# Gate and up products of both feed-forwards: weights stationary, tokens moving, in an adaLN block of scan and experts

## The chip, the cores and the metric

One core of one Trainium2 chip. The metric is the device time of one execution in microseconds (us), the median of three runs.

## What is computed

`x` is 2 batches of 2048 tokens of 256 numbers. The block adds a gated selective scan (layer norm, projection to 96 channels, convolution of 3 taps, scan with 16 states, projection back) and then a gated feed-forward. The change touches the feed-forward alone. Cut to that:

```python
h = layernorm(x) * (1 + cb) + sb                      # 4096 tokens x 256
logits = h @ router_w.T                               # 8 experts, top 1
shared = silu(h @ shared_gate_w) * (h @ shared_up_w) @ shared_down_w        # 256 -> 512 -> 256
xr = h * sigmoid(top logit)                           # for the expert chosen
gate, up = split(xr @ gate_up_proj[e])                # 256 -> 2 x 512
routed = (up * silu(gate)) @ down_proj[e]             # 512 -> 256
x = x + gb * (shared + routed)
```

## The kernel before

A tile is 128 tokens (`P`); there are 32 (`NT`). Every float32 product of a feed-forward is made of bfloat16 parts: an operand is a high part plus a low part, and three matmuls (high x high, high x low, low x high) are summed in PSUM. `KD` = 2 and `KF` = 4 are the numbers of 128-wide pieces of the 256 and of the 512 inner columns.

**Three stages.** (1) Four chunks of 24 slots walk through the scan (`walk(slot, ...)`). Each slot is a scan on VectorE (DVE, L1219) with its work on GpSimd, ScalarE and TensorE; into the slots of a chunk the shared feed-forward of the chunk before is laid, one tile each three slots (`ffn_slot`, offsets `IN_T`, `GATE`, `UP`, `HID`, `HID_T`, `HID_HI`, `HID_LO`, `DOWN`, `RES`). 19 tiles are done there. (2) `end_step(s)`: the other 13 tiles of the shared feed-forward, one each step, with the routing (`routing`: one-hot rows, counts, row ids) on DVE beside them. When the row ids are there, GpSimd starts gathering rows. (3) `step5(s)`: 39 expert tiles (`RT`), each of 128 gathered rows of one expert, whose number `e` is read from memory into a register; the last two end steps are interleaved with the first expert steps (`JOIN`).

**An expert step on TensorE before** (`step5`, L1908 to L1945): two transposes of the gathered rows into bank 2 (`transposes`, L1655); `value_load` of `e` (L1917); `product` for gate and up (L1669 to L1671), where the 128 tokens of `hT` are the stationary operand and 512 columns of weights move, so that the result has tokens on partitions; four float32 transposes of the finished product `av` into bank 6 (`a_transposes`, L1676); `value_load` again (L1938); and `product` for the down projection, with `aT` stationary and 256 columns of weights moving. The steps are a pipeline: in step s TensorE does the gate and up of tile s-1, the transposes of tile s-2 and the down product of tile s-3.

The address of an expert's weights depends on the register:

```python
def part(e, k, lo, n):
    return WRb[:, bass.ds(e * 6 * PW + k * PW + lo, n)]
```

so ahead of each matmul with a new address TensorE's sequencer executes one fused register operation (FUSED_REGOPS in the trace). In the group of three matmuls of `product` there are two addresses, `wh(k)` (used twice) and `wl(k)`.

**The other engines.** ScalarE: copy of bank 2 to `hT` high (L997), silu of the gate (L1000), copy of bank 6 to `aT` high (L1003). DVE: low parts (L1480, L1488), product with the up bank into `av` (L1485), scaling and residual (L1492, L1496, L1499). GpSimd: gathers (L633, L640) and scatters (L650); each scatter waits for the landing of the one before. In `end_step` the same roles are at L967, L970, L976 (ScalarE) and L1434, L1458, L1459, L1465, L1469 (DVE).

Of the kernel before, what the change touches and what calls it, by code (L numbers as in the profile page):

```python
# [11 lines left out]
P = 128  # L12
# [23 lines left out]
IN_T, IN_HI, IN_LO, GATE, UP, TANH, HID, HID_T, HID_HI, HID_LO, DOWN, RES = 0, 1, 2, 2, 3, 3, 4, 5, 6, 7, 7, 8  # L36
# [63 lines left out]
def adaln_block(nc, x, lnw, lnb, inW, convw, convb, xW, dtW, dtb, alog, dpar, outW, rW, guW, dnW,  # L100
                sgW, suW, sdW, cond, wmod, consts, selc, out):
    ctx = ExitStack()
    with ctx:
# [114 lines left out]
        def Hflat(t0, n):  # L218
# [21 lines left out]
                 "wo woe wos oh rk pos smx stn sco hs3 xe rt8 lg8 ht5 htv5 gu5 sg5 a5 at5 atv5 y5 yv5 yb5 ysd0 ysd1").split() + [f"xt{i}" for i in range(NBUF)] + [f"xg{i}" for i in range(NBUF)] + [f"cs{i}" for i in range(NCS)] + "pi pv gg atl htl atl5 htl5 rin0 rin1 gat whi wlo wst0 wst1 wrl".split()  # L240
# [112 lines left out]
        def wgu(W, k, half):  # L353
            return W[:, k * 2 * FF + half * FF:k * 2 * FF + (half + 1) * FF]

# [316 lines left out]
        def _(act):  # L672
# [185 lines left out]
            def ffn_slot(f, j):  # L858
# [3 lines left out]
                if (u := tile_at(f, j, HID_HI)) is not None:  # L862
                    act.wait_ge(S["atp"], q + u + 1)
                    nc.scalar.activation(flat(aT[:, u % 2, 0, :, :]), PS[:, 6, :], ACT.Copy).then_inc(S["atv"], 1)
# [99 lines left out]
            def end_step(s):  # L964
                if (q := FIRST_END + s) < Q3:
                    act.wait_ge(S["ht"], q + 1)
                    nc.scalar.activation(flat(hT[:, q % 2, 0, :, :]), PS[:, 2, 0:D], ACT.Copy).then_inc(S["htv"], 1)  # L967
# [6 lines left out]
                if (q := FIRST_END + s - 2) < NT:  # L974
                    act.wait_ge(S["atp"], q + 1)
                    nc.scalar.activation(flat(aT[:, q % 2, 0, :, :]), PS[:, 6, :], ACT.Copy).then_inc(S["atv"], 1)  # L976
# [36 lines left out]
        def _(v):  # L1013
# [240 lines left out]
            def ffn_slot(f, j):  # L1254
# [3 lines left out]
                if (u := tile_at(f, j, HID)) is not None:  # L1258
# [8 lines left out]
                    V.tensor_tensor(av[:, p, :], av[:, p, :], PS[:, 4, :], ALU.mult).then_inc(S["a"], 1)  # L1267
# [156 lines left out]
            def end_step(s):  # L1424
# [5 lines left out]
                if s == 8:  # L1430
                    score_end(NC - 1)
                if (q := FIRST_END + s) < Q3:
# [16 lines left out]
                if (q := FIRST_END + s - 1) < NT:  # L1449
# [9 lines left out]
                    V.tensor_tensor(av[:, p, :], av[:, p, :], PS[:, gate_bank(q), :], ALU.mult).then_inc(S["a"], 1)  # L1459
# [3 lines left out]
                if (q := FIRST_END + s - 2) < NT:  # L1463
                    v.wait_ge(S["atv"], q + 1)
                    V.tensor_tensor(flat(aT[:, q % 2, 1, :, :]), PS[:, 6, :], flat(aT[:, q % 2, 0, :, :]),  # L1465
                                    ALU.subtract).then_inc(S["atl"], 1)
                if s >= 1 and (q := FIRST_END + s - 3) < NT:
                    v.wait_ge(S["y3"], q + 1)
                    V.tensor_tensor(Rt(q // U, q % U), Rt(q // U, q % U), PS[:, 3, 0:D], ALU.add).then_inc(S["r3"], 1)  # L1469
# [7 lines left out]
            def step5(s):  # L1477
                if s < RT:
# [3 lines left out]
                if 1 <= s <= RT:  # L1482
                    p = (s - 1) % 2
                    v.wait_ge(S["sg5"], s)
                    V.tensor_tensor(av[:, p, :], sg[:, p, :], PS[:, bank5(s - 1) + 1, :], ALU.mult).then_inc(S["a5"], 1)  # L1485
                if 2 <= s <= RT + 1:
                    v.wait_ge(S["atv5"], s - 1)
                    V.tensor_tensor(flat(aT[:, s % 2, 1, :, :]), PS[:, 6, :], flat(aT[:, s % 2, 0, :, :]),  # L1488
                                    ALU.subtract).then_inc(S["atl5"], 1)
                if s >= 3:  # L1490
# [8 lines left out]
                    V.tensor_tensor(yb[:, t % 2, :], yb[:, t % 2, :], H[:, NBUF + t % NBUF, :], ALU.add).then_inc(S["yb5"], 1)  # L1499

# [8 lines left out]
        def _(pe):  # L1509
# [175 lines left out]
            def ffn_slot(c, f, n, j):  # L1685
# [6 lines left out]
                if (u := tile_at(f, j, UP)) is not None:  # L1692
# [6 lines left out]
                    product(PS[:, 5, :], KD, hT[:, u % 2], lambda k: wgu(WSh, k, 1), lambda k: wgu(WSl, k, 1)) \  # L1699
# [7 lines left out]
                if (u := tile_at(f, j, GATE)) is not None:  # L1707
                    pe.wait_ge(S["htv"], q + u + 1)
                    if there(f, u - 1):
                        pe.wait_ge(S["a"], q + u)  # L1710
                    product(PS[:, 4, :], KD, hT[:, u % 2], lambda k: wgu(WSh, k, 0), lambda k: wgu(WSl, k, 0),
                            (S["htl"], q + u + 1)).then_inc(S["gg"], 1)
                if (u := tile_at(f, j, HID_T)) is not None:
                    pe.wait_ge(S["a"], q + u + 1)
                    if there(f, u - 1):
                        pe.wait_ge(S["atl"], q + u)
                    a_transposes(u % 2, "atp")
# [133 lines left out]
            def end_step(s):  # L1851
# [15 lines left out]
                if (q := FIRST_END + s - 1) < NT:  # L1867
# [6 lines left out]
                    if s >= 1:  # L1874
                        product(PS[:, gate_bank(q), :], KD, hT_of(q), lambda k: wgu(WSh, k, 0), lambda k: wgu(WSl, k, 0)) \
                            .then_inc(S["gg"], 1)
# [118 lines left out]
```

## Time and profile before

| what | us |
|---|---|
| median of three runs (732.55 to 734.06) | 733.49 |
| the profiled execution, its own time | 732.33 |
| its span, first to last instruction | 730.5 |
| scan stage with 19 shared tiles | to about 450 |
| end steps | about 450 to 537 |
| expert steps, first to last gate/up product | 540.6 to 714.3 |

The span is what the trace covers; some 1.8 us of the execution's own time lie around it. The profile counts an engine as busy while an instruction runs; TensorE's matmuls overlap, so the distance between starts, not the length of one, is what a matmul costs. "PE" is TensorE's matmuls, "PEld" its weight loads, "PEldq" instructions of its sequencer, DVE VectorE, ACT ScalarE, POOL GpSimd.

### The profile page before, as it was taken

The numbers are of one execution on the slowest core, as the hardware profiler recorded it, in microseconds if no ns is written. First come the engines' busy times: TensorE is split into PE (matmuls) and PEld (weight loads), VectorE is DVE, ScalarE is ACT, GpSimd is POOL, SyncE is SP. The second block draws the span as 40 slices with busy tenths as digits, with TensorE's granted clock in tenths as the row PEclk, the third lists the DMA queues.
The fourth block names the chain that finished last, engine by engine and source line by source line (L and its number), as shares of the span: only waits on it lengthen the run. The fifth ranks groups of instructions, "written<-read, shape, count | busy, mean of one in ns | idle before, by whom it ended". The sixth has DMA issues, their size and how long they took to land.

```text
span 730.5 us, 11091 instructions
## 1 busy us (share of the span) xinstructions
PE 599.8 (82%) x3232; PEld 351.3 (48%) x3232; DVE 553.3 (76%) x1099; ACT 336.9 (46%) x706; POOL 430.9 (59%) x436
## 2 busy tenths in 40 slices
PE   3775668866867689995889889899789999999994
PEld 1532434433322244542445445566456666666662
DVE  5878998787877878889898987657936666666663
ACT  0348547676436565466544544364123333333330
POOL 1274786546996568985567765340057666666622
PEclk9998879998997899998899999999889999999998
DMA  7803223214656345453675558934033232222310
GB/s 218 218 0 101 76 59 99 79 57 127 186 178 205 101 144 153 151 190 117 209 251 161 161 179 286 429 156 144 30 101 102 84 84 85 71 87 89 87 34 9
DMA packets 58189, 96.75 MB, mean 132 GB/s; under 512 B 12009, under 2 KB 29684, under 8 KB 57013
## 3 DMA queue, kind: packets, MB, share of 16 engines
q1 hardware_dynamic: 49300, 80.27, 34.4%
q0 software_dynamic: 5616, 14.43, 6.8%
q10 hardware_dynamic: 3216, 1.35, 0.8%
q8 instruction: 30, 0.49, 0.3%
q14 instruction: 27, 0.21, 0.1%
HBM read 70.58 MB, written 26.35 MB: 133 GB/s over the span
## 4 chain that ended last, share of the span: by engine, by line
PE 52%; DVE 24%; issue 9%; POOL 6%; ACT 5%; DMA 2%; SPq 0%; DVEq 0%; POOLq 0%; ACTq 0%
PE PS L1669 9%; PE PS L1670 9%; PE PS L1671 9%; DVE WR L1219 5%; PE PS L1612 5%; DVE PS L1212 4%; PE PS L1676 3%; POOL WR L585 3%; PE PS L1555 2%; PE PS L1655 2%; PE PS L1603 2%; PE PS L1565 1%; PE PS L1513 1%; PE PS L1547 1%; PE PS L1662 1%
## 5 line engine op out<-in xcount | busy, mean ns | idle before, releaser
L585 POOL TENSOR_TENSOR WR<-WR 128x512 f32<-128x512 f32 x96 | 125.5, 1309 | 68.6 <-DVE WR L1219 65.6
L1219 DVE TENSOR_TENSOR_SCAN WR<-WR,PS 128x512 f32<-128x512 f32 x96 | 122.9, 1280 | 9.0 <-issue 4.6
L1612 PE MATMUL PS<-WR,CST 128*128 128x512 f32 x192 | 110.7, 660 | 3.3 <-POOL WR L585 3.3
L1603 PE MATMUL PS<-WR 96*128 96x512 bf16 x96 | 39.7, 415 | 63.0 <-DVE WR L1219 61.5
L834 ACT ACTIVATE WR<-H,WR 128x512 f32<-128x512 f32 x96 | 68.8, 717 | 34.0 <-DVE WR L1219 33.6
L1485 DVE TENSOR_TENSOR av<-sg,PS 128x512 f32<-128x512 f32 x39 | 26.8, 687 | 65.4 <-ACT sg L1000 65.4
L633 POOL DMA_INDIRECT H<-xs,idin x39 | 39.6, 1015 | 58.9 <-DVEq L1394 47.4
L650 POOL DMA_INDIRECT out<-yb,idout x39 | 39.3, 1009 | 52.2 <-DVE yb L1499 38.9
L1212 DVE TENSOR_TENSOR PS<-H,PS 128x512 f32<-128x512 f32 x96 | 65.7, 685 | 0.1
L1000 ACT ACTIVATE sg<-PS 128x512 f32<-128x512 f32 x39 | 23.3, 597 | 86.4 <-PE PS L1671 86.4
L1669 PE MATMUL PS<-WR,hT 128*128 x156 | 59.6, 382 | 0.0
L1670 PE MATMUL PS<-WR,hT 128*128 x156 | 59.6, 382 | 0.0
L1671 PE MATMUL PS<-WR,hT 128*128 x156 | 59.5, 381 | 0.0
L1603 PEld LDWEIGHTS PS<-WR 96*128 96x128 bf16 x96 | 9.5, 99 | 91.6 <-DVE WR L1219 74.0
L1676 PE MATMUL PS<-CST,av 128*128 128x128 f32 x284 | 43.3, 276 | 4.2 <-DVE aT L1465 3.9
L1612 PEld LDWEIGHTS PS<-WR,CST 128*128 128x128 f32 x192 | 39.6, 210 | 13.3 <-POOL WR L585 6.9
L640 POOL DMA_INDIRECT H<-xr,idin x39 | 37.8, 969 | 11.9 <-issue 11.6
L1669 PE MATMUL PS<-WR,aT 128*128 x156 | 42.5, 273 | 1.1 <-DVE yb L1496 1.1
L1676 PEld LDWEIGHTS PS<-CST,av 128*128 128x128 f32 x284 | 35.1, 142 | 17.3 <-DVE av L1459 4.6
L1670 PE MATMUL PS<-WR,aT 128*128 x156 | 42.5, 273 | 0.0
L1671 PE MATMUL PS<-WR,aT 128*128 x156 | 42.5, 273 | 0.0
L616 POOL TENSOR_TENSOR yb<-WR,yb 128x512 bf16<-128x512 f32 x24 | 26.9, 1120 | 18.8 <-ACT yb L912 18.1
(258 smaller groups left out, 1531.0 us busy)
## 6 DMA issues: line engine op xcount, KB each, us to landing
WR<-crows SPq DMA_DIRECT2D x64, 192.0 KB, 3.3
WR<-wsp SPq DMA_DIRECT2D x8, 1536.0 KB, 15.6
WR<-crows SPq DMA_DIRECT2D x64, 128.0 KB, 3.3
WR<-in_L_ffn_gate_up_proj SPq DMA_DIRECT2D x32, 256.0 KB, 3.3
wsp<-yb SPq DMA_DIRECT2D x24, 256.0 KB, 2.1
wsp<-WR SPq DMA_DIRECT2D x24, 256.0 KB, 2.1
WR<-crows SPq DMA_DIRECT2D x64, 64.0 KB, 3.6
WR<-in_L_ffn_down_proj SPq DMA_DIRECT2D x16, 256.0 KB, 3.0
```

What stands on the lines that cost most here:

```text
L585: nc.gpsimd.tensor_tensor(g[:, k % 2, :], hs[:, k % NH, :], cs[:, k % NCS, :], ALU.mult).then_inc(S["g"], 1)
L633: gp.indirect_dma_start(out=H[:, t % NBUF, :], out_offset=None, in_=xs[:, :], in_offset=bass.IndirectOffsetOnAxis(ap=idin[:, t:t + 1], axi ...
L650: gp.indirect_dma_start(out=of, out_offset=bass.IndirectOffsetOnAxis(ap=idout[:, t:t + 1], axis=0), in_=yb[:, t % 2, :], in_offset=None, b ...
L834: nc.scalar.activation(dA[:, k % 2, :], dl(c, X), ACT.Exp, scale=Apar[:, i:i + 1]) \
L1212: ch.link(V.tensor_tensor(PS[:, i % 2, :], ww(c, X), PS[:, i % 2, :], ALU.mult))
L1219: V.tensor_tensor_scan(hs[:, k % NH, :], dA[:, k % 2, :], PS[:, i % 2, :], state[:, i:i + 1], ALU.mult, ALU.add).then_inc(S["sc"], 1)
L1603: T.matmul(PS[:, i % 2, :], sel[0:SR, i, :], parts(c, SR), start=True, stop=True) \
L1612: T.matmul(PS[:, 3, :], ident, g[:, (c * NTILE + i) % 2, :], start=(i in (0, NA)), stop=(i in (NA - 1, NTILE - 1))).then_inc(S["y"], 1)
L1669: T.matmul(o, lhs[:, 0, k, :], wh(k), start=(k == 0), stop=False)
L1670: T.matmul(o, lhs[:, 0, k, :], wl(k), start=False, stop=False)
L1671: last = T.matmul(o, lhs[:, 1, k, :], wh(k), start=False, stop=(k == n - 1))
L1676: last = T.transpose(PS[:, 6, k * P:(k + 1) * P], av[:, p, k * P:(k + 1) * P], ident)
```

## The change

`product` for gate and up is replaced by a new function `hidden`, in both feed-forwards. A 128x128 piece of the weights is the stationary operand and the 128 tokens of `hT` move, so the result comes out with the inner columns on partitions, which is the form the down product needs. A gate or up bank is filled in four quarters of 128 columns, each of 2 x 3 matmuls. The four transposes of `av` go. DVE's product (silu times up) is written to bank 6, from which ScalarE and DVE make the high and low parts of `aT` as before. The down product of a tile moves one step earlier. In `step5` the gate has its own semaphore, `gg5`, so silu starts before the up bank is done. In the steps of ScalarE and DVE the operations of the earlier tile (copy and low part of `aT`, scaling and residual) are put ahead of those of the later one.

```diff
-IN_T, IN_HI, IN_LO, GATE, UP, TANH, HID, HID_T, HID_HI, HID_LO, DOWN, RES = 0, 1, 2, 2, 3, 3, 4, 5, 6, 7, 7, 8
+IN_T, IN_HI, IN_LO, GATE, UP, TANH, HID, HID_HI, HID_LO, DOWN, RES = 0, 1, 2, 2, 3, 3, 4, 5, 6, 7, 8
...
+        def wcol(W, k, half, m):
+            lo = k * 2 * FF + half * FF + m * P
+            return W[:, lo:lo + P]
...
             def step5(s):
+                if 2 <= s <= RT + 1:
+                    act.wait_ge(S["a5"], s - 1)
+                    nc.scalar.activation(flat(aT[:, s % 2, 0, :, :]), PS[:, 6, :], ACT.Copy).then_inc(S["atv5"], 1)
                 if s < RT:
...
-                    act.wait_ge(S["gu5"], s)
+                    act.wait_ge(S["gg5"], s)
                     nc.scalar.activation(sg[:, (s - 1) % 2, :], PS[:, bank5(s - 1), :], ACT.Silu).then_inc(S["sg5"], 1)
-                if 2 <= s <= RT + 1:
-                    act.wait_ge(S["at5"], s - 1)
-                    nc.scalar.activation(flat(aT[:, s % 2, 0, :, :]), PS[:, 6, :], ACT.Copy).then_inc(S["atv5"], 1)
...
@@ DVE, step5
+                if 1 <= s <= RT:
+                    p = (s - 1) % 2
+                    v.wait_ge(S["sg5"], s)
+                    v.wait_ge(S["gu5"], s)
+                    if s >= 2:
+                        v.wait_ge(S["atl5"], s - 1)
+                    else:
+                        v.wait_ge(S["atl"], NT)
+                    V.tensor_tensor(PS[:, 6, :], sg[:, p, :], PS[:, bank5(s - 1) + 1, :], ALU.mult).then_inc(S["a5"], 1)
...
-            def a_transposes(p, sname):
-                for k in range(KF):
-                    last = T.transpose(PS[:, 6, k * P:(k + 1) * P], av[:, p, k * P:(k + 1) * P], ident)
-                last.then_inc(S[sname], 1)
+            def hidden(bank, h, wh, wl, low=None):
+
+                def quarter(m):
+                    return PS[:, bank, m * P:(m + 1) * P]
+                for m in range(KF):
+                    for k in range(KD):
+                        T.matmul(quarter(m), wh(k, m), h[:, 0, k, :], start=(k == 0 and (m == 0 or low is None)), stop=False)
+                        if low is None:
+                            T.matmul(quarter(m), wh(k, m), h[:, 1, k, :], start=False, stop=False)
+                        last = T.matmul(quarter(m), wl(k, m), h[:, 0, k, :], start=False, stop=(low is None and k == KD - 1))
+                if low is not None:
+                    pe.wait_ge(*low)
+                    for m in range(KF):
+                        for k in range(KD):
+                            last = T.matmul(quarter(m), wh(k, m), h[:, 1, k, :], start=False, stop=(m == KF - 1 and k == KD - 1))
+                return last
...
@@ TensorE, end_step
-                if s >= 1 and (q := FIRST_END + s - 2) < NT:
-                    pe.wait_ge(S["a"], q + 1)
-                    pe.wait_ge(S["atl"], q)
-                    if s == 1:
-                        pe.wait_ge(S["htl"], q + 1)
-                    a_transposes(q % 2, "atp")
-                if s >= 1 and (q := FIRST_END + s - 3) < NT:
+                if (q := FIRST_END + s - 2) < NT:
                     pe.wait_ge(S["atl"], q + 1)
-                    pe.wait_ge(S["lgc"], min(q + 3, Q3))
+                    pe.wait_ge(S["lgc"], min(q + 2, Q3))
                     pe.wait_ge(S["r3"], q)
                     product(PS[:, 3, 0:D], KF, aT[:, q % 2], lambda k: wdn(WSh, k, batch(q)),
                             lambda k: wdn(WSl, k, batch(q))).then_inc(S["y3"], 1)
@@ TensorE, step5
                     for half in range(2):
-                        last = product(PS[:, bank5(s - 1) + half, :], KD, hT[:, p],
-                                       lambda k: part(e, 2 * k + half, 0, FF),
-                                       lambda k: part(e, 2 * k + half, FF, FF))
-                    last.then_inc(S["gu5"], 1)
+                        last = hidden(bank5(s - 1) + half, hT[:, p],
+                                      lambda k, m: part(e, 2 * k + half, m * P, P),
+                                      lambda k, m: part(e, 2 * k + half, FF + m * P, P))
+                        last.then_inc(S[("gg5", "gu5")[half]], 1)
                 if 2 <= s <= RT + 1:
-                    pe.wait_ge(S["a5"], s - 1)
+                    e = pe.value_load(eidi[0:1, s - 2:s - 1], min_val=0, max_val=E - 1)
+                    pe.wait_ge(S["atl5"], s - 1)
                     if s >= 3:
-                        pe.wait_ge(S["atl5"], s - 2)
-                    else:
-                        pe.wait_ge(S["atl"], NT)
-                    a_transposes(s % 2, "at5")
-                if s >= 3:
-                    e = pe.value_load(eidi[0:1, s - 3:s - 2], min_val=0, max_val=E - 1)
-                    pe.wait_ge(S["atl5"], s - 2)
-                    if s >= 4:
-                        pe.wait_ge(S["yv5"], s - 3)
+                        pe.wait_ge(S["yv5"], s - 2)
                     else:
                         pe.wait_ge(S["r3"], NT)
-                    product(PS[:, 3, 0:D], KF, aT[:, (s - 3) % 2], lambda k: part(e, 4 + k // 2, (k % 2) * D, D),
+                    product(PS[:, 3, 0:D], KF, aT[:, s % 2], lambda k: part(e, 4 + k // 2, (k % 2) * D, D),
```

## Rows read from the trace of the kernel before

**Rows 1.** Busy time by stretch: us, then each engine (instructions), PE clock, DMA.

```profile
450.00:495.00 45.00, 41.43 (x349) 28.59 (x348) 29.84 (x82) 19.20 (x41) 15.86 (x21) 1.00 0.71 292
545.00:711.00 166.00, 166.00 (x1090) 110.19 (x1089) 103.32 (x216) 54.13 (x112) 104.20 (x105) 1.00 0.28 81
```

**Rows 2.** TensorE's matmuls in time: start us, us, engine, line, what.

```profile
640.20 0.38 PE L1669 MATMUL PS<-WR,hT 128*128 x1
640.41 0.38 PE L1670 MATMUL PS<-WR,hT 128*128 x1
...
641.49 0.60 PE L1676 MATMUL PS<-CST,av 128*128 128x128 f32 x4
641.93 0.27 PE L1669 MATMUL PS<-WR,aT 128*128 x1
642.04 0.27 PE L1670 MATMUL PS<-WR,aT 128*128 x1
...
646.05 0.60 PE L1676 MATMUL PS<-CST,av 128*128 128x128 f32 x4
```

**Rows 3.** L1669, its sequencer's register operations, 545 to 711 us.

```profile
L1669 PEldq FUSED_REGOPS  x292: 46/46/79, 547.1 to 711.0; - x146
```

**Rows 4.** Register operations of two products: ns min/median/max, first to last start.

```profile
L1669 PEldq FUSED_REGOPS  x4: 46/46/60, 642.3 to 643.0; - x4
L1670 PEldq FUSED_REGOPS  x4: 46/46/46, 642.4 to 643.2; - x4
...
L1669 PEldq FUSED_REGOPS  x4: 46/46/74, 717.3 to 718.1; - x4
L1670 PEldq FUSED_REGOPS  x4: 46/46/46, 717.4 to 718.3; - x4
```

**Rows 5.** Waits and loads of an expert's number on TensorE's sequencer, several windows.

```profile
L1917 PEldq TENSOR_LOAD <-eidi x2: 297/302/308, 641.5 to 646.1; - x2
...
L1933 PEldq EVENT_SEMAPHORE  x1: 51/51/51, 549.3 to 549.3; - x1
...
L1938 PEldq TENSOR_LOAD <-eidi x1: 310/310/310, 549.4 to 549.4; - x1
...
L1938 PEldq TENSOR_LOAD <-eidi x5: 297/298/308, 703.0 to 718.4; - x5
```

**Rows 6.** TensorE's weight loads in time, the last but one down product.

```profile
717.39 0.10 PEld L1669 LDWEIGHTS PS<-WR,aT 128*128 128x128 bf16 x1 [0.58 <-issue]
717.51 0.10 PEld L1670 LDWEIGHTS PS<-WR,aT 128*128 128x128 bf16 x1
717.53 0.10 PEld L1671 LDWEIGHTS PS<-WR,aT 128*128 128x128 bf16 x1
717.64 0.10 PEld L1669 LDWEIGHTS PS<-WR,aT 128*128 128x128 bf16 x1
```

**Rows 7.** The routing's matmuls of 78 columns, each with its own weight load.

```profile
529.81 0.34 PE L1846 MATMUL PS<-H 128*128 128x78 bf16 x5
```

**Rows 8.** Who waited for whom, the whole trace: us, times, longest.

```profile
DVE LG L1260 <- PE PS L1681: 14.2, 12, 3.1
```

**Rows 9.** The first gate product of the expert steps, in time.

```profile
540.57 0.63 PE L1669 MATMUL PS<-WR,hT 128*128 x1
541.00 0.63 PE L1670 MATMUL PS<-WR,hT 128*128 x1
```

**Rows 10.** The last gate/up product and the last scatter, in time.

```profile
711.56 0.38 PE L1669 MATMUL PS<-WR,hT 128*128 x1
...
713.94 0.38 PE L1671 MATMUL PS<-WR,hT 128*128 x1
...
725.39 0.98 POOL L650 DMA_INDIRECT out<-yb,idout  x1 [1.95 <-DMA out<-yb,idout]
```

**Rows 11.** Costliest groups: count, busy us, mean ns, idle before.

```profile
L1485 DVE TENSOR_TENSOR av<-sg,PS 128x512 f32<-128x512 f32 x39 | 26.8, 687 | 65.4 <-ACT sg L1000 65.4
L1003 ACT ACTIVATE aT<-PS 128x512 bf16<-128x512 f32 x39 | 23.1, 592 | 1.6 <-PE PS L1676 1.6
```

More of the change, by code:

```diff
@@ L239, in adaln_block @@
                  "rv3 sq3 nm3 n3 h2 h3 ht htv gu sgs a atp atv y3 r3 lgc "
-                 "wo woe wos oh rk pos smx stn sco hs3 xe rt8 lg8 ht5 htv5 gu5 sg5 a5 at5 atv5 y5 yv5 yb5 ysd0 ysd1").split() + [f"xt{i}" for i in range(NBUF)] + [f"xg{i}" for i in range(NBUF)] + [f"cs{i}" for i in range(NCS)] + "pi pv gg atl htl atl5 htl5 rin0 rin1 gat whi wlo wst0 wst1 wrl".split()
+                 "wo woe wos oh rk pos smx stn sco hs3 xe rt8 lg8 ht5 htv5 gg5 gu5 sg5 a5 at5 atv5 y5 yv5 yb5 ysd0 ysd1").split() + [f"xt{i}" for i in range(NBUF)] + [f"xg{i}" for i in range(NBUF)] + [f"cs{i}" for i in range(NCS)] + "pi pv gg atl htl atl5 htl5 rin0 rin1 gat whi wlo wst0 wst1 wrl".split()
         S = {n: sem("s_" + n) for n in names}
@@ L964, in end_step @@
             def end_step(s):
+                if s >= 1 and (q := FIRST_END + s - 2) < NT:
+                    act.wait_ge(S["a"], q + 1)
+                    nc.scalar.activation(flat(aT[:, q % 2, 0, :, :]), PS[:, 6, :], ACT.Copy).then_inc(S["atv"], 1)
                 if (q := FIRST_END + s) < Q3:
@@ L1266, in ffn_slot @@
                     ch.link(V.scalar_tensor_tensor(av[:, p, :], sg[:, p, :], 1.0, PS[:, 5, :], ALU.add, ALU.mult))
-                    V.tensor_tensor(av[:, p, :], av[:, p, :], PS[:, 4, :], ALU.mult).then_inc(S["a"], 1)
+                    if there(f, u - 1):
+                        v.wait_ge(S["atl"], q + u)
+                    V.tensor_tensor(PS[:, 6, :], av[:, p, :], PS[:, 4, :], ALU.mult).then_inc(S["a"], 1)
                 if (u := tile_at(f, j, RES)) is not None:
@@ L1431, in end_step @@
                     score_end(NC - 1)
+                if s >= 1 and (q := FIRST_END + s - 3) < NT:
+                    v.wait_ge(S["y3"], q + 1)
+                    V.tensor_tensor(Rt(q // U, q % U), Rt(q // U, q % U), PS[:, 3, 0:D], ALU.add).then_inc(S["r3"], 1)
+                if (q := FIRST_END + s - 2) < NT:
+                    v.wait_ge(S["atv"], q + 1)
+                    V.tensor_tensor(flat(aT[:, q % 2, 1, :, :]), PS[:, 6, :], flat(aT[:, q % 2, 0, :, :]),
+                                    ALU.subtract).then_inc(S["atl"], 1)
                 if (q := FIRST_END + s) < Q3:
@@ L1477, in step5 @@
             def step5(s):
+                if 2 <= s <= RT + 1:
+                    v.wait_ge(S["atv5"], s - 1)
+                    V.tensor_tensor(flat(aT[:, s % 2, 1, :, :]), PS[:, 6, :], flat(aT[:, s % 2, 0, :, :]),
+                                    ALU.subtract).then_inc(S["atl5"], 1)
                 if s < RT:
@@ L1698, in ffn_slot @@
                         pe.wait_ge(S["x1"], f * U + 2 * PROJ[j - 2] + 2)
-                    product(PS[:, 5, :], KD, hT[:, u % 2], lambda k: wgu(WSh, k, 1), lambda k: wgu(WSl, k, 1)) \
+                    hidden(5, hT[:, u % 2], lambda k, m: wcol(WSh, k, 1, m), lambda k, m: wcol(WSl, k, 1, m)) \
                         .then_inc(S["gu"], 1)
@@ L1710, in ffn_slot @@
                         pe.wait_ge(S["a"], q + u)
[L1711 to L1717, printed above, removed]
+                    hidden(4, hT[:, u % 2], lambda k, m: wcol(WSh, k, 0, m), lambda k, m: wcol(WSl, k, 0, m),
+                           (S["htl"], q + u + 1)).then_inc(S["gg"], 1)
                 if (u := tile_at(f, j, DOWN)) is not None:
@@ L1874, in end_step @@
                     if s >= 1:
-                        product(PS[:, gate_bank(q), :], KD, hT_of(q), lambda k: wgu(WSh, k, 0), lambda k: wgu(WSl, k, 0)) \
+                        hidden(gate_bank(q), hT_of(q), lambda k, m: wcol(WSh, k, 0, m), lambda k, m: wcol(WSl, k, 0, m)) \
                             .then_inc(S["gg"], 1)
-                    product(PS[:, gate_bank(q) + 1, :], KD, hT_of(q), lambda k: wgu(WSh, k, 1), lambda k: wgu(WSl, k, 1)) \
+                    hidden(gate_bank(q) + 1, hT_of(q), lambda k, m: wcol(WSh, k, 1, m), lambda k, m: wcol(WSl, k, 1, m)) \
                         .then_inc(S["gu"], 1)
@@ L1887, in end_step @@
                     in8(u + 1)
-                if s >= 1 and (q := FIRST_END + s - 2) < NT:
-                    pe.wait_ge(S["a"], q + 1)
-                    pe.wait_ge(S["atl"], q)
-                    if s == 1:
-                        pe.wait_ge(S["htl"], q + 1)
-                    a_transposes(q % 2, "atp")
-                if s >= 1 and (q := FIRST_END + s - 3) < NT:
+                if (q := FIRST_END + s - 2) < NT:
                     pe.wait_ge(S["atl"], q + 1)
-                    pe.wait_ge(S["lgc"], min(q + 3, Q3))
+                    pe.wait_ge(S["lgc"], min(q + 2, Q3))
                     pe.wait_ge(S["r3"], q)
```

24 lines of the change are left out of this document (4 added, 20 removed).

## Prediction

> **What bounds the kernel now.** I first read the busy time by stretch [rows 1]. Between 545 and 711 us, the expert steps, TensorE has a matmul in flight for all 166.00 us, while DVE is busy for 103 and ScalarE for 54; the clock granted is 1.00. In the end steps up to 495 us TensorE is busy for 41.4 of 45. So these two stretches go at TensorE's pace, and the question is what paces TensorE. The timeline of its matmuls gives the price of each kind as the distance of two starts, since they overlap [rows 2]: 512 moving columns 0.2155 us (640.20 to 640.41, and so on down the product), 256 columns 0.109 (641.93 to 642.04), four float32 transposes 0.44 (641.49 to 641.93). A step has 12 of the first, 12 of the second, four transposes of `av` and two of the rows: 2.59 + 1.31 + 0.44 + 0.22 = 4.56 us, and the trace has 4.56 from one L1676 to the next (641.49 to 646.05). The array's work explains the step entirely.
>
> The second view is the one that decides: TensorE's sequencer. Every weight slice of an expert has an address that depends on a register, and the trace shows a register operation ahead of each new address. L1669 has 292 of them in 166 us, some 36 steps, so 8 a step, and L1670 as many [rows 3]: 16 a step for 24 matmuls (the third matmul of a group uses the first one's address again). They take 46 ns each, but come no closer than about an eighth of a microsecond. The eight of a gate/up product run from 642.3 to 643.2, the eight of a down product at the end of the kernel from 717.3 to 718.3 [rows 4]: 1.9 us for 14 distances, 0.136 each. At 717 us nothing is queued in the array, and one sees that the matmuls wait for the register operations and not the other way: weight loads start at 717.39, 717.51 and 717.64 where a new address is needed and only 0.02 after another (717.53) where none is [rows 6]. That is 0.12 at the least. I take 0.133, near the upper end, because irregular distances are in it.
>
> Reading the expert's number is dear too. From its load at 641.5 to the first register operation of the product at 642.3 are 0.8 us [rows 4, 5]. Between the last register operation and the load lie 0.1 us (718.3 to 718.4) [rows 4, 5], and 0.1 more where a wait is in between (549.3 to 549.4) [rows 5]. So 0.9 to 1.0 us for each of the two products of a step.
>
> The sequencer thus needs 14 x 0.133 + 2 x 1.0 = 3.9 us a step before the change. It lies hidden behind 4.56 us of array work, with 0.7 us to spare.
>
> **The change, part by part.**
>
> *Array work of an expert step.* Gate and up become 2 x 4 x 2 x 3 = 48 matmuls of 128 columns, each with its own weight load, for 12 of 512. No bfloat16 matmul of 128 columns is in the trace. The straight line through 512 (0.2155) and 256 (0.109) [rows 2] gives 0.0557; matmuls of 78 columns with a new weight load each come at (0.34 - 0.198) / 4 = 0.0355 (0.198 is one's length) [rows 7], on the same line, so a load does not hold up even shorter ones. 48 x 0.0557 = 2.67. The transposes of `av` (0.44) go. 2.67 + 1.31 + 0.22 = 4.20: 0.35 less than before.
>
> *Sequencer work of an expert step.* This is what grows. A group of three matmuls still has two addresses, but there are 16 groups instead of 4: 32 register operations for gate and up, and 8 for down as before. The numbers of pairs between them, one and two in turn, are those of the rows. 31 + 7 = 38 distances x 0.133 = 5.05, plus 1.0 ahead of gate/up and 0.9 ahead of down, where the load now comes before the wait: 6.95 us. That is over the 4.20 of the array, so nothing hides it any more. Bounds: at 0.12 it is 6.46, at 0.15 it is 7.60.
>
> *From first to last product.* Before, the starts lie at 540.57 [rows 9] and 711.56 [rows 10], 171.0 us for 38 steps. After, 38 x 6.95 = 264.1: **+93.1 us** (+74.5 to +117.8).
>
> *The last product itself* took 711.56 to 713.94 + 0.38 = 714.32, 2.76 us. Issue makes it 31 x 0.133 + 0.25 = 4.4: +1.6.
>
> *Behind it.* Before, 16.2 us pass to the end (730.5), the last 5.1 of them from the start of the last scatter at 725.39 [rows 10]; four scatters, 3 us apart, had piled up at the pace of a 4.5 us step plus a step of pipeline. After: product 0.69, copy 0.59, low part 0.69 [rows 11] and three hand-overs make 2.3 us, in which TensorE does the down product before; the last down product needs its load and eight register operations and ends about 4.2 after, scaling and residual 0.9; the scatter before it has started at 3.4 and takes 3. So the last starts at 6.4 and ends at 11.5: -4.7 (bounds -3 and -6).
>
> *End steps.* The addresses are fixed, so no register operation stands in the way. A tile gives 0.44 and costs 2.67 - 2.59: -0.35. Nine steps up to 495 us are at TensorE's pace: -3.1. In the other four DVE's routing sets the pace. Bounds 0 and -4.6 (all 13). DVE's operations stay as many; in the new order the copy and low part of `aT` no longer follow the product at once, so their wait is filled by the routing and the residual.
>
> *The joint.* The last down product of the shared tiles, at half clock between the first two transposes, has moved ahead of the gathers' landing. The first expert product waits for the low part of `hT` and for 0.8 us of number loading meanwhile anyway: -0.5 (0 to -2.5).
>
> *The scan stage.* 19 tiles lose 0.35 of TensorE's work each, but the pace is DVE's. DVE waits 14.2 us for the router's matmuls behind the up product [rows 8]; I give -1 (0 to -6.6, each tile in full).
>
> *Order in front of DVE's product, own semaphore for the gate.* The chain from up product to down product is 2.3 us and the next gate/up product alone takes 4.2, so both are worth nothing as long as the sequencer sets the pace. DVE's 103 us in 166 become the same work in more time. If that cover were gone, the chain would show at most 2.3 us a step.
>
> Sum: 93.1 + 1.6 - 4.7 - 3.1 - 0.5 - 1.0 = +85.4. The profiled execution took 732.33, so 817.7 by its own time; the median of three is 1.2 higher, so about **819 us**, 11.6% slower. (A measurement here tells about 0.2% from no change.)
>
> **Rivals.**
>
> 1. *The register operations are paced by the queue behind them, and run at their own 46 ns when there is room.* Then the step is the array's 4.20: 38 x 4.20 - 171.0 = -11.4, no longer last product, -4.7, -3.1, -1.5: 712 us. This is the case that ends faster. It decides as soon as a register operation with its matmuls costs less than (4.20 - 1.9) / 38 = 0.06 us. For it speaks that the products of the rows mostly ran behind a full queue. Against it: rows 6, where the queue is empty and the distance is the same. 5%.
>
> 2. *TensorE's clock falls in the expert steps.* They use the array for 4.20 of 6.95 us where it was full. At half clock 512 columns take 0.43 (540.57 to 541.00) [rows 9], so 48 x 0.107 + 12 x 0.213 + 0.43 = 8.1 us a step, over the 6.95: +44 if it lasted, +22 if half the time. In the end steps to 495 us the clock held 1.00 at 92% busy; the new share of time with a matmul in flight is about 85%, as each stays in flight for about 0.2 us. 843 us, 12%.
>
> 3. *Weight loads don't hide behind 128 columns.* The bound from the rows is the length of a load, 0.10 us [rows 6]: 48 x 0.10 = 4.8 for a tile. In the expert steps 4.8 + 1.5 = 6.3 is still under 6.95, but the 13 end steps pay 4.8 - 2.59 - 0.44 = 1.8 each instead of gaining: +23 + 3, 845 us at most, some 832 at half of it. Against it: loads 0.0355 apart [rows 7]. 6%. [...]
>
> **How the numbers follow.** Forecast 74%, with its own range 799 to 845 from the 0.12 and 0.15 of a register operation; rivals 5%, 12%, 6%; 3% for anything else, half of it faster. Rival 3 and half of rival 2 fall into the same range. For 8 in 10 I give 797 to 845. Faster 0.06, same 0.01, slower 0.93.
>
> **What would show it.** In the profile after: 40 register operations an expert step; 6.5 to 7.6 us from one L1655 pair to the next; TensorE idle ahead of the groups, put down to "issue"; ScalarE and DVE waiting for gate and up all the more; matmuls of 128 columns 0.056 apart in the end steps, in groups of three every 0.26 in the expert steps. I am wrong if the register operations come closer than 0.12, if there are fewer than 40 because addresses are shared or hoisted, or if the clock drops in rows of the expert steps.

## The result, and the profile after

| | before | after |
|---|---|---|
| median, us (range, runs) | 733.75 (732.55 to 734.06, 4) | 827.07 (823.63 to 831.24, 4) |
| the profiled execution, own time / span | 732.33 / 730.5 | 824.22 / 822.4 |

The changed kernel is slower: the ratio is 1.126, with a 95% interval of 1.1216 to 1.1303. The forecast was 819, range 797 to 845.

The same two stretches as in [rows 1]: us, then each engine's busy time (instructions), PE clock, DMA.

```profile
450.00:495.00 45.00, 39.66 (x565) 36.69 (x564) 29.40 (x78) 18.54 (x41) 15.84 (x21) 1.00 0.71 290
545.00:711.00 166.00, 141.43 (x1460) 109.44 (x1459) 70.89 (x141) 36.88 (x70) 72.92 (x76) 1.00 0.20 58
```

In the expert steps TensorE was busy for all 166 us before; now for 141 (85%), and every other engine has lost a third of its share. None of them took TensorE's place as the bound: they only wait longer. The clock is 1.00 in both stretches.

TensorE's matmuls in an expert step, where [rows 2] had 512 columns every 0.22 us; start us, us, engine, line:

```profile
651.04 0.23 PE L1692 MATMUL PS<-hT,WR 128*128 128x128 bf16 x1
651.10 0.22 PE L1694 MATMUL PS<-hT,WR 128*128 128x128 bf16 x1
651.16 0.23 PE L1695 MATMUL PS<-hT,WR 128*128 128x128 bf16 x1
651.28 0.23 PE L1692 MATMUL PS<-hT,WR 128*128 128x128 bf16 x1
...
651.53 0.23 PE L1692 MATMUL PS<-hT,WR 128*128 128x128 bf16 x1
```

A group of three takes 0.25 us (651.04, 651.28, 651.53). In an end step, where addresses are fixed, the same three lines come like this:

```profile
448.33 0.22 PE L1692 MATMUL PS<-hT,WSh 128*128 128x128 bf16 x1
448.39 0.22 PE L1694 MATMUL PS<-hT,WSh 128*128 128x128 bf16 x1
448.44 0.22 PE L1695 MATMUL PS<-hT,WSl 128*128 128x128 bf16 x1
448.50 0.22 PE L1692 MATMUL PS<-hT,WSh 128*128 128x128 bf16 x1
```

That is 0.17 us a group, 0.056 a matmul, the price read off the line through 512 and 256 columns. So the array can do a group in 0.17 and is given one every 0.25. What gives them is TensorE's sequencer, of which the next rows are (count: ns min/median/max, first to last), answering to [rows 3, 4, 5]:

```profile
L1692 PEldq FUSED_REGOPS  x378: 46/46/60, 545.1 to 710.1; - x189
L1695 PEldq FUSED_REGOPS  x379: 46/46/46, 545.0 to 710.3; - x190
...
L1681 PEldq FUSED_REGOPS  x92: 46/46/79, 548.7 to 705.0; - x92
...
L1944 PEldq TENSOR_LOAD <-eidi x24: 297/335/540, 547.8 to 710.4; - x24
```

In 166 us there are 757 register operations for gate and up, where [rows 3] with L1670 had 16 a step for everything. Over the whole trace there are 40 a step, and a step (from one number load of L1930 to the next, the steps at either end left out) takes 7.09 us on average, 6.8 to 7.3. Neighbouring register operations lie 124 ns apart by the median, 133 by the mean, over 1482 pairs: 1229 of them are 124 or 125 ns, and the rest, up to 284, make the mean.

Last, the waits that grew (engine, tile, line, who was waited for: us, times, longest) and the first and last products and scatter, to be held against [rows 9, 10, 11]:

```profile
POOL out L654 <- DVE yb L1502: 137.5, 36, 6.3
DVE PS L1511 <- PE PS L1695: 99.0, 39, 3.9
ACT aT L1001 <- DVE PS L1511: 89.0, 39, 2.4
ACT sg L1007 <- PE PS L1695: 78.7, 38, 3.2
...
PEld PS L1681 <- issue: 40.2, 43, 2.4
...
PE PS L1681 <- issue: 33.6, 42, 2.3
```

```profile
538.68 0.28 PE L1692 MATMUL PS<-hT,WR 128*128 128x128 bf16 x1 [0.44 <-issue]
...
805.81 0.23 PE L1692 MATMUL PS<-hT,WR 128*128 128x128 bf16 x1 [0.30 <-issue]
...
817.32 0.98 POOL L654 DMA_INDIRECT out<-yb,idout  x1 [1.93 <-DMA out<-yb,idout]
```

The waits of GpSimd, DVE and ScalarE lead to TensorE, and TensorE's own ahead of the down product are put down to "issue", time in which it waited for nothing that the profile shows: 33.6 us for the matmuls of L1681 in 42 times, 40.2 for its weight loads in 43. In the expert steps the sequencer's number load (L1944) and the first register operation of the product fall into that time.

Against the 91.9 us by which the profiled execution is longer (824.22 - 732.33): from first to last product 805.81 - 538.68 = 267.1 instead of 171.0, +96.1; the last product 4.36 (to 810.17) instead of 2.76, +1.6; behind it 12.25 instead of 16.2, -3.9; the first product 1.9 earlier. Sum +91.9.

### The profile page after: what moved, and what is told of

Read it like the earlier page. It is cut to its first block, busy times and chain, and to the rows that moved or that the text cites. A ratio compares the mean times of both kernels' runs of the same rounds, so it can differ in the third digit from the quotient of the medians.

```text
span 822.4 us, 16571 instructions
## 1 busy us (share of the span) xinstructions
PE 649.1 (79%) x5504; PEld 456.1 (55%) x5504; DVE 562.8 (68%) x1099; ACT 343.0 (42%) x706; POOL 428.7 (52%) x436
## 4 chain that ended last, share of the span: by engine, by line
PE 52%; DVE 23%; issue 13%; ACT 5%; POOL 4%; DMA 1%; SPq 0%; DVEq 0%; POOLq 0%; ACTq 0%
PE PS L1692 12%; PE PS L1695 8%; PE PS L1694 6%; DVE WR L1223 5%; PE PS L1624 5%; DVE PS L1216 4%; PE PS L1681 3%; PE PS L1682 2%; PE PS L1683 2%; PE PS L1567 2%; POOL WR L589 2%; PE PS L1667 2%; PE PS L1615 1%; PE PS L1525 1%; PE PS L1577 1%
## 5 line engine op out<-in xcount | busy, mean ns | idle before, releaser
L1692 PE MATMUL PS<-hT,WR 128*128 128x128 bf16 x624 | 142.2, 228 | 10.7 <-issue 10.1
L1695 PE MATMUL PS<-hT,WR 128*128 128x128 bf16 x624 | 142.2, 228 | 0.0
L1694 PE MATMUL PS<-hT,WR 128*128 128x128 bf16 x624 | 137.1, 220 | 0.0
L1511 DVE TENSOR_TENSOR PS<-sg,PS 128x512 f32<-128x512 f32 x39 | 27.2, 696 | 99.0 <-PE PS L1695 99.0
L1692 PEld LDWEIGHTS PS<-hT,WR 128*128 x624 | 60.0, 96 | 40.6 <-issue 21.3
L1681 PE MATMUL PS<-WR,aT 128*128 x156 | 42.8, 275 | 31.4 <-issue 30.4
L637 POOL DMA_INDIRECT H<-xs,idin x39 | 37.2, 954 | 56.1 <-DVEq L1400 44.5
L1695 PEld LDWEIGHTS PS<-hT,WR 128*128 x624 | 60.1, 96 | 10.9 <-issue 1.3
L1692 PE MATMUL PS<-hT,WSh 128*128 128x128 bf16 x384 | 63.2, 228 | 0.0
L1695 PE MATMUL PS<-hT,WSl 128*128 128x128 bf16 x384 | 63.1, 228 | 0.0
L1694 PEld LDWEIGHTS PS<-hT,WR 128*128 x624 | 61.9, 99 | 0.0
L1001 ACT ACTIVATE aT<-PS 128x512 bf16<-128x512 f32 x39 | 23.3, 597 | 89.0 <-DVE PS L1511 89.0
L1007 ACT ACTIVATE sg<-PS 128x512 f32<-128x512 f32 x39 | 23.3, 597 | 80.8 <-PE PS L1695 78.7
```

Source lines behind the costliest of these rows:

```text
L637: gp.indirect_dma_start(out=H[:, t % NBUF, :], out_offset=None, in_=xs[:, :], in_offset=bass.IndirectOffsetOnAxis(ap=idin[:, t:t + 1], axi ...
L1681: T.matmul(o, lhs[:, 0, k, :], wh(k), start=(k == 0), stop=False)
L1692: T.matmul(quarter(m), wh(k, m), h[:, 0, k, :], start=(k == 0 and (m == 0 or low is None)), stop=False)
L1694: T.matmul(quarter(m), wh(k, m), h[:, 1, k, :], start=False, stop=False)
L1695: last = T.matmul(quarter(m), wl(k, m), h[:, 0, k, :], start=False, stop=(low is None and k == KD - 1))
```

## Experiments

The first four take the sequencer's work away bit by bit; the second group puts it where the array covers it; two test DVE's order; two the shared part. Where one time is given it is one execution, and such times scatter by some us (the kernel before: 732.6 to 738.9 over 13 in one series, and 738.8 once beside experiments 1, 2 and 4), so the step in the profile is the firmer measure. "Step" is the mean distance of two silu operations (L1007 and its counterparts) in the profile, without the ones at either end, 4.52 before and 7.09 after. (Before, every regular distance is the 4.56 of the prediction; one of 3.25 near the start makes the mean 4.52.)

**1. No register operation at all, in the new kernel and in the old.**

```diff
             def part(e, k, lo, n):
-                return WRb[:, bass.ds(e * 6 * PW + k * PW + lo, n)]
+                return WRb[:, k * PW + lo:k * PW + lo + n]
...
-                    e = pe.value_load(eidi[0:1, s - 1:s], min_val=0, max_val=E - 1)
+                    e = 0
```

The same is done at the load ahead of the down product. Both kernels thus compute every tile with the weights of expert 0.

> The changed kernel with every expert tile computed with expert 0's weights at a fixed address (no number is loaded, no register operation; the output of tokens of other experts is not the reference's). My theory, the sequencer's register operations and number loads pace the expert step (7.09 us): the step falls to the array's 4.2 to 4.4 us, so 38 x 2.8 = 106 us less than 827, some 717 us (712 to 725). [...] Rival, the new order of DVE and ScalarE: the step stays at 7 us.

> The same done to the kernel before (control). My theory: register operations and loads (3.9 us a step) lie hidden behind 4.56 us of array work, so the time stays at 733 within 1 us, and the step at 4.55. Rival, they hold the array up in part already there: the step falls under 4.45 and the time under 729.

Measured: 717.5 us and a step of 4.25 for the new form, 733.3 and 4.52 for the old. The stretch 545 to 700 us of the two, in this order:

```profile
545.00:700.00 155.00, 154.20 (x2265) 148.54 (x2263) 107.33 (x220) 57.38 (x109) 101.98 (x103) 1.00 0.30 86
```

```profile
545.00:700.00 155.00, 155.00 (x1017) 102.85 (x1016) 96.47 (x201) 50.73 (x104) 101.91 (x102) 1.00 0.30 85
```

With the addresses fixed the new form keeps TensorE busy for 154.2 of 155 us and is 16 us faster than the old. Its regular steps take 4.21, the array's work. So the 110 us between 827 and 717 are register operations and number loads, and weight loads, DVE or ScalarE have no visible part in them. In the old form the same work costs nothing: it lay behind the array, and the regular step is 4.56 with it and without it.

**2. One number load a tile.** The register of the gate/up product is kept for the down product of the same tile.

```diff
                     e = pe.value_load(eidi[0:1, s - 1:s], min_val=0, max_val=E - 1)
+                    regs[s - 1] = e
...
-                    e = pe.value_load(eidi[0:1, s - 2:s - 1], min_val=0, max_val=E - 1)
+                    e = regs.pop(s - 2)
```

> The changed kernel with one load of the expert's number a tile: the down product uses the register of its tile's gate/up product. 40 register operations stay. My theory: the 0.27 + 0.88 us between the last register operation of gate/up and the first of down shrink to one distance with a wait (0.2 to 0.3), so 0.8 to 0.9 us a step, 31 to 36 us in all: 791 to 796 us, step 6.25. Rival, the load is hidden behind what is queued in the array: 827, step 7.1.

Measured: 793.6, step 6.29. A load with what hangs on it costs 0.80 us of a step when the sequencer is the bound; 34 us in all.

**3. Sixteen register operations fewer** (the low parts of gate and up are those of expert 0).

```diff
             def part(e, k, lo, n):
+                if lo >= FF and k < 4:
+                    return WRb[:, k * PW + lo:k * PW + lo + n]
                 return WRb[:, bass.ds(e * 6 * PW + k * PW + lo, n)]
```

> The changed kernel with the low parts of gate and up at the fixed addresses of expert 0 (two number loads stay; 24 register operations a step, 16 fewer; outputs differ in their low bits for the other experts). Theory, 0.133 us for each register operation: the step falls by 16 x 0.133 = 2.1 to 4.96 us, 747 us (743 to 752). Rival, the price hangs on matmuls with a register in their address, of which 48 + 12 become 44: it falls by 27%, 1.4 us a step, 774 us.

Measured: 744.3, step 4.94: 2.15 us less for 16 operations, 0.134 each. The same matmuls are issued in the same order; only their addresses are constants. The saving shows in two places: the groups of gate and up now come at the array's 0.167 us, and ahead of the down product the distance of two matmul starts shrinks from 1.03 to 0.32 us, because the sequencer has run ahead of the array by then.

**4. Half as many, each with twice the arithmetic, in blocks ahead of the products.** An address is three additions and multiplications, and with nothing between them six of these came out as one register operation here, the 16 addresses of a gate product as eight operations of 74 ns (`WBASE` is where `WRb` lies in memory). One number load a tile, as in 2; the down product has its own block.

```diff
+            def addresses(e, cs, byte):
+                for c in cs:
+                    pe.compute_val((e * 6 * PW + c) * 2 + (WBASE + byte))
...
                     for half in range(2):
+                        addresses(e, [(2 * k + half) * PW + lo + m * P for m in range(KF) for k in range(KD) for lo in (0, FF)], 2 * (P - 1))
                         last = hidden(bank5(s - 1) + half, hT[:, p],
```

> As after_one_load, and the addresses are worked out ahead of each product, two to an instruction (six additions and multiplications each instead of three): 16 + 4 register operations a step ahead of the products, none between matmuls. Theory, a price for each FUSED_REGOPS with the matmul that waits for it (0.133), whatever it holds: 20 x 0.133 + 0.9 = 3.6 us plus matmul issue; the step becomes the array's, 4.2 to 4.8 us, 715 to 740 us. Rival, the price goes by the additions in it: 0.133 x 2 for each, no gain over after_one_load (791 to 796). Rival, the issue of a matmul with a register in its address is what costs (0.06 to 0.07 for each of 60): 60 x 0.065 + 20 x 0.08 + 0.9 = 6.4, no gain either.

Measured: 733.3, step 4.66. The second half of a block of eight by count, length and first to last start, and behind it the gate product in time:

```profile
L1925 PEldq FUSED_REGOPS  x4: 74/74/74, 641.6 to 642.0; - x4
```

```profile
641.59 0.38 PE L1667 MATMUL PS<-CST,H 128*128 128x128 f32 x2
642.23 0.22 PE L1692 MATMUL PS<-hT,WR 128*128 128x128 bf16 x1 [0.26 <-issue]
642.28 0.22 PE L1694 MATMUL PS<-hT,WR 128*128 128x128 bf16 x1
```

Twice the arithmetic lengthens an operation from 46 to 74 ns, but these four lie 0.133 us apart (641.608 to 642.005), hardly more than the small ones. The price is mostly by the instruction. Behind a block the 60 matmuls with a register in their address run at the array's 0.056 and 0.109, so that is not what costs. The 0.41 above experiment 1's 4.25 is the array waiting for a block: the gate product, which has the number load and eight register operations ahead of it, starts 0.33 us late on average (0.26 of it idle time above), and the up product 0.1.

**5. The same, spread out: one operation ahead of each group of three matmuls**, in gate, up and down.

```diff
+            def pair(e, k, lo, n, byte):
+                for c in (k * PW + lo, k * PW + FF + lo):
+                    pe.compute_val((e * 6 * PW + c) * 2 + (WBASE + byte))
+                return part(e, k, lo, n)
...
-                                      lambda k, m: part(e, 2 * k + half, m * P, P),
+                                      lambda k, m: pair(e, 2 * k + half, m * P, P, 2 * (P - 1)),
```

> One number load a tile, and the two addresses of each group of three matmuls worked out in one register operation just ahead of the group: 20 register operations a step, spread instead of in blocks. Theory, about 0.133 us for a register operation whatever it holds, and nothing for a register in a matmul's address: a group takes the sequencer 0.13 and the array 0.167, so the step becomes the array's 4.20 to 4.27 us (4.66 when the operations stood in blocks ahead of the products), 38 x 0.42 = 16 us under after_one_load_packed: 717 us (714 to 722), faster than the kernel before by 2%. Rival, the three matmuls behind a register operation add to it in the sequencer (0.133 + 3 x 0.02 or more): 16 x 0.19 + 4 x 0.327 + 0.9 = 5.2 us, 755 us. Rival, the step stays at 4.66 for another reason (waits): 733.

Measured: 722.3 (721.2 to 725.3), ratio to the kernel before 0.9838 (0.9792 to 0.9884), step 4.38. The forecast of 717 was 5 too low. (In its profile 1.6 us were lost in the end steps, where a stretch at half clock fell on matmuls; the granted clock of 450 to 495 us is 0.96 there and 1.00 in the kernel before.) Eight operations now lie 0.153 apart:

```profile
L1925 PEldq FUSED_REGOPS  x8: 74/74/74, 640.7 to 641.8; - x8
```

0.153 is 0.029 more than the 0.124 of a small one, as 74 ns are 28 more than 46: so a register operation with matmuls behind it costs its length plus 0.078 us. I had taken 0.133 from the blocks without matmuls. 0.153 is still under the 0.167 of a group, but the sequencer gains only 0.014 a group, less by the mean distance of 0.162, and the number load sets it back each step.

**6. The check behind the load taken out.** Three comparisons and an assertion on the number's range, in one operation of 151 ns and one of 18.

```diff
-                    e = pe.value_load(eidi[0:1, s - 1:s], min_val=0, max_val=E - 1)
+                    e = pe.value_load(eidi[0:1, s - 1:s]).with_bounds(min_val=0, max_val=E - 1)
```

> As group_packed, without the three comparisons and the assertion on the expert's number behind its load (they take from 643.68 to 643.97 in the profile of group_packed, 0.29 us a step). Theory, the sequencer still paces that kernel by a little (its work a step is 4.38, the array's 4.20): it falls to 4.09, the array becomes the limit, step 4.20 to 4.25, 5 to 7 us less: 716 us (714 to 718). Rival, the 0.18 us over 4.20 are hand-overs that the sequencer has no part in: 721 to 722.

Measured: 716.7 (714.6 to 716.7), ratio 0.9767 (0.9739 to 0.9795), step 4.24:

```profile
545.00:700.00 155.00, 154.36 (x2281) 149.13 (x2279) 108.63 (x220) 57.41 (x110) 101.83 (x103) 1.00 0.30 86
```

This row is that of experiment 1, now with addresses that depend on the expert: the register operations are all hidden again, and the new form is 2.3% faster than the kernel before.

**7. VectorE's product ahead of scaling and residual**, the other order than the change has, on the kernels of experiment 6 and of the change.

```diff
+                if 1 <= s <= RT:
+                    p = (s - 1) % 2
...
+                    V.tensor_tensor(PS[:, 6, :], sg[:, p, :], PS[:, bank5(s - 1) + 1, :], ALU.mult).then_inc(S["a5"], 1)
                 if s >= 3:
                     t = s - 3
...
-                if 1 <= s <= RT:
-                    p = (s - 1) % 2
...
-                    V.tensor_tensor(PS[:, 6, :], sg[:, p, :], PS[:, bank5(s - 1) + 1, :], ALU.mult).then_inc(S["a5"], 1)
```

> As group_packed_unchecked, with VectorE's product of the expert steps ahead of scaling and residual instead of behind them. By the dependencies: bank 3 comes free 0.7 (product) + 0.4 us after the up product, and TensorE's next down product waits for it, as its sequencer has nothing else in between: step 4.2 + 1.1 = 5.3, 757 us. Rival, something else covers it: 716 us.

> The changed kernel with VectorE's product of the expert steps ahead of scaling and residual. There 1.15 us of number loading already lie between the up and the down product, about what scaling now comes later: step 7.09 to 7.3, 827 to 835 us. If the order mattered as it does without the loading it would be 7.09 + 1.1, 869 us.

Measured: 804.4 and 872.6. Both expectations were too low; the second time is near the 869 named for the case that the order matters as much as without the loading. The second kernel in time, behind an up product:

```profile
643.19 0.23 PE L1695 MATMUL PS<-hT,WR 128*128 128x128 bf16 x1
643.51 0.70 DVE L1501 TENSOR_TENSOR PS<-sg,PS 128x512 f32<-128x512 f32 x1 [2.73 <-PE PS L1695]
644.12 0.48 DVE L1504 SCALAR_TENSOR_TENSOR tmp<-tmp,bflag,MODB 128x256 f32<-128x256 f32 x1
...
644.63 0.42 DVE L1508 TENSOR_TENSOR yb<-PS,tmp 128x256 f32<-128x256 f32 x1
...
645.33 0.28 PE L1681 MATMUL PS<-WR,aT 128*128 x1 [1.91 <-DVE yb L1508]
```

TensorE idles 1.91 us ahead of this down product and 1.9 on average ahead of the others, because bank 3 comes free only behind product, scale row and scaling. I had left out the scale row's 0.48 us. In the changed kernel the idle time there is 0.8 on average (0.7 to 1.05), so the other order costs 1.1 us a step even with the sequencer as bound: 8.19 against 7.09. The half clock told of below is not what makes this difference, as the six steps at full clock that stand right behind another step at full clock take 8.1 to 8.3. The number load covers less than I said, since the down product's first address is still to be worked out behind the wait.

The rest of the 804 is the clock. The same stretch in the two kernels:

```profile
545.00:700.00 155.00, 110.60 (x1428) 100.92 (x1427) 68.83 (x140) 36.87 (x70) 70.53 (x73) 0.93 0.21 61
```

```profile
545.00:700.00 155.00, 118.65 (x1203) 96.79 (x1201) 53.81 (x108) 31.05 (x59) 61.41 (x64) 0.90 0.19 57
```

The granted clock, a mean of stretches at full clock (1.00 in the trace) and at half clock (0.50), is 0.93 and 0.90. In the first kernel most steps take 6.29 us (4.2 + 2.05), and those with a stretch at half clock some 7.95.

**8. The shared part alone, and its DVE order.** The first kernel has the change in scan stage and end steps and the old expert steps. The second has, on top of experiment 5:

```diff
+                if (u := BURST.get(s)) is not None:
+                    low8(u)
+                    low8(u + 1)
                 if (q := FIRST_END + s - 1) < NT:
                     if q < Q3:
...
-                if (u := BURST.get(s)) is not None:
-                    low8(u)
-                    low8(u + 1)
```

> The change in the shared feed-forward alone (scan stage and end steps); the expert steps as in the kernel before. By the terms of the prediction for end steps, joint and scan stage: -3.1 - 0.5 - 1.0 = -4.6, 729 us. By the profile after (first expert product 1.9 us earlier, the end steps' freed 0.35 a tile gone into waits for VectorE): -1 to -2, 731.5 to 732.5. Rival, the shared part is worth nothing or costs: 733.5 or more.

> As group_packed, and in the end steps of the last chunk's tiles VectorE makes their low parts ahead of its product and not behind it, so that the router's matmuls don't wait for them (0.36 us a step in the profile after). If this wait holds the end steps up: four steps x 0.3 to 0.7, 1 to 3 us under group_packed. Rival, VectorE's routing sets when the row ids are there, and the time stays: within 0.7 us of group_packed. Rival, the product and all behind it come later: 1 us more.

Measured: 729.5 (10 runs), ratio 0.9934 (0.9908 to 0.996), step 4.52; and 725.1 (722.2 to 728.0) against 722.3 for group_packed, no gain, with ranges that overlap. The wait that the second one was to remove, in the changed kernel:

```profile
483.77 0.69 DVE L1473 TENSOR_TENSOR PS<-av,PS 128x512 f32<-128x512 f32 x1
484.38 0.75 DVE L1424 TENSOR_TENSOR H<-PS,H 128x256 bf16<-128x256 f32 x2
...
484.85 0.51 PE L1705 MATMUL PS<-wrp,H 128*128 128x8 bf16 x9 [0.36 <-DVE H L1424]
```

With the low parts first this wait is gone, and TensorE idles longer ahead of the down product instead (1.05 us at 477.2, 1.16 at 483.6). The down product starts there 0.10 us after the end of DVE's copy of the router's logits (L1468), which now stands behind the low parts; the low part of `aT` had been ready for 2.9 us and more. DVE's chain paces these steps; whichever of its results comes last, TensorE waits for it.

## Why the prediction was right, and where it was not

*What bounds the kernel before*: shown by experiment 1; 3.9 us of sequencer work cost nothing there.

*Array work, 4.20 us*: shown. The fixed kernel's step is 4.25 (4.21 in regular steps), and 128 columns are 0.056 apart. This answers rival 3: weight loads hide. Each lasts 0.10 us, and a pair of weight load and matmul of 128 columns still starts every 0.056 us at full clock, in end steps and in the 160 us of expert steps of experiment 1.

*Sequencer work, 6.95 us*: 7.09. The 38 distances of 0.133 held (5.05). The load ahead of gate/up is 0.27 + 0.77 = 1.04 (forecast 1.0), that ahead of down 0.14 + 0.88 = 1.01 (forecast 0.9). The second is the mis-sized term: the load of L1944 itself takes 0.39 us on average and up to 0.55, where that of L1930 takes the 0.30 of [rows 5]. Why was not tried. The 0.14 us a step would be 5 us over 38 steps; the first distance, while the pipeline fills, is 2.1 shorter than the others, and so the way from first to last product was too short by 3 (+93.1 forecast, +96.1 measured).

*Last product*: +1.6 forecast and measured. *Behind it*: -4.7 forecast, -3.9 measured.

*End steps, joint, scan stage*: -3.1, -0.5 and -1.0 forecast, -4.6 together; the profiled execution shows -1.9. Its marks are the end of the shared work in the scan stage (row transposes of the first end step) and the first gather:

```profile
444.79 0.28 PE L1667 MATMUL PS<-CST,H 128*128 128x128 f32 x1
```

```profile
532.61 1.27 POOL L637 DMA_INDIRECT H<-xs,idin  x1 [44.53 <-DVEq L1400]
```

In the kernel before they are at 444.82 and 534.00: 89.2 us from mark to mark, and 87.8 after. So the end steps gave 1.4 us, not 3.1, and not where I had put the gain.

The failed step is "nine steps up to 495 us are at TensorE's pace: -3.1". The row transposes of the end steps from the second on, up to the last ones before 495 us, lie 41.7 us apart before (449.70 to 491.41) and 41.7 after (451.63 to 493.31). The 0.35 us that TensorE saves on a tile goes mostly into waits. The first of them in the changed kernel, in its first end step:

```profile
450.05 0.17 DVE L1465 COPY LG<-PS 128x8 f32<-128x8 f32 x1
450.32 0.27 PE L1681 MATMUL PS<-WSh,aT 128*128 128x256 bf16 x1 [0.31 <-issue]
```

The down product shares bank 3 with the router's logits and waits until DVE has copied them (L1909). The change takes away the transposes that lay between router and down product, and in each of the first four end steps (the last three of them lie in the 41.7 us) the down product now starts 0.10 us after the end of that copy, with 0.31, 0.30, 0.31 and 2.29 us of idle time ahead of it; in the kernel before only the fourth had any, 1.88. Later steps have the wait for low parts of experiment 8 (0.36 and 0.09). This was read from the traces; no run moved the copy or the bank by itself.

DVE's last routing operation ahead of the row ids (L1381, then L1387) starts at 528.36 us in both profiles. The 1.4 us arise behind it. Before and after, the operation behind which the row ids are made, and the first of the row ids:

```profile
531.29 0.69 DVE L1465 TENSOR_TENSOR aT<-PS,aT 128x512 bf16<-128x512 f32 x1 [1.23 <-ACT aT L976]
532.31 0.23 DVE L1386 COPY H<-PS 128x78 f32<-128x78 f32 x1
```

```profile
530.31 0.70 DVE L1473 TENSOR_TENSOR PS<-av,PS 128x512 f32<-128x512 f32 x1
530.91 0.23 DVE L1392 COPY H<-PS 128x78 f32<-128x78 f32 x1
```

In the old order the row ids stand behind the low part of `aT`, for which DVE waits 1.23 us until transposes and ScalarE's copy are done, and behind the residual; in the new order they stand behind the product alone. The prediction names this wait and gives it no term.

The distance from mark to mark is firm: 89.2 us in both profiles with the old end steps and 87.8 in eight of ten with the new ones. The other two have 89.4 (the stretch at half clock named in experiment 5) and 90.2 (not followed up). From gather to first product it is 6.1 instead of 6.6, the 0.5 of the joint. The scan stage gave nothing in this execution, and DVE's wait for the router there [rows 8] is 14.0 us as before (14.2). Over the kernels with the same scan stage its end lies between 442.8 and 445.5, and once at 448.7 (before: 444.8 and 445.7), which is why the shared part alone comes out at -4.7 by medians, and -3.7 by its profile. So the size of the scan stage's term is known only to a few microseconds.

*The order in front of DVE's product*, which I said was worth nothing while the sequencer sets the pace: wrong, by experiment 7. It changed no number of the sum, since the change brings the order along, but without it the changed kernel took some 45 us more, of which 5.9 lie ahead of the first expert product, where the two kernels are the same (538.68 and 544.57). What I had left out is that bank 3 comes free only behind the scaling.

*Rival 1*, register operations at their own 46 ns when there is room: excluded; experiments 2 to 5 have them 0.124 apart at the least. Between two of them 0.078 us pass beside the profiled 46 ns, and as much beside the 74. What fills this time, no run here tells apart.

*Rival 2*, the clock: it held 1.00 at 85% busy in the changed kernel. In experiment 7, with 1.9 us of idle time in each step, it fell again and again, and a step with a stretch at half clock was 1.7 us longer (7.95 against 6.29). So such a fall was seen in experiment 7, but not in the expert steps of the changed kernel; what sets it off, no run here tells apart. (By its own terms this rival gives 819 + 22 = 841 us, not 843.)

## What to carry to other kernels

Count a matmul's address as an instruction: where it depends on a register, each new address cost the sequencer here 0.124 us by the median, with matmuls of 512 columns as with those of 128, so cutting matmuls from 512 to 128 columns moved the bound from the array (0.056 each) to the sequencer. Before giving up such a form, work out two addresses in one register operation just ahead of the group that uses them, load the register once, and drop checks on it: here this turned 12.6% slower into 2.3% faster. And when a stage is "at the pace" of one engine, ask what each product waits for besides its operands: work that is taken away may have covered such a wait, as the transposes covered the copy of the logits, and the gain stops there.

## What the runs showed of the hardware that I had not expected

A register operation costs TensorE's sequencer its profiled length plus 0.078 us with matmuls behind it (46 + 78, 74 + 78 ns), and plus 0.059 when another register operation follows. Operations in a block let the array run dry (0.26 us idle behind the number load and the eight of experiment 4, step 4.66), while the same operations spread over the groups do so much less (step 4.38). The range check behind a number load cost some 5.5 us of a 722 us kernel (722.3 to 716.7, and a step of 4.38 to 4.24).
